# Layer norms' roots behind the products, a centred projection sent out transposed, two head groups in one strip, no spare products among the scores

**Profiler page.** How to read it: one execution, slowest core, us unless ns; L and a number is a source line. 1 busy time by engine, 2 the same in 40 slices (tenths; PEclk the granted TensorE clock), 3 DMA queues, 4 the chain that set the end, 5 groups by cost and what they waited for, 6 DMA issues and landing times.

```text
span 79.7 us, 1931 instructions; the slowest of 8 cores (78.9 to 79.9 us)
## 1 busy us (share of the span) xinstructions
PE 68.5 (86%) x613; PEld 49.2 (62%) x613; DVE 49.4 (62%) x125; ACT 36.8 (46%) x68; POOL 18.0 (23%) x42
## 2 busy tenths in 40 slices
PE   0995899979999889768899999999999989699650
PEld 0322753367788666426799998899999535253430
DVE  3134248967794048453878698817895677599750
ACT  0710114056827841792535536936794822524720
POOL 5136799002109921542000000000000003300000
PEclk9999999999999999999999999999999999999999
DMA  0879899976989699897199999989400000000002
GB/s 0 164 177 297 232 290 187 239 151 47 225 279 279 173 304 286 212 310 230 68 283 218 308 285 301 238 338 228 183 4 0 0 0 0 0 8 0 0 0 58
DMA packets 5387, 13.15 MB, mean 165 GB/s; under 512 B 785, under 2 KB 1634, under 8 KB 5378
## 3 DMA queue, kind: packets, MB, share of 16 engines
q1 hardware_dynamic: 5090, 12.71, 60.0%
q10 hardware_dynamic: 288, 0.33, 1.6%
HBM read 12.92 MB, written 0.11 MB: 163 GB/s over the span
## 4 chain that ended last, share of the span: by engine, by line
PE 57%; DVE 19%; issue 9%; POOL 5%; DMA 4%; ACT 2%; DVEq 1%; POOLq 0%; ACTq 0%
PE banks L714 20%; PE banks L725 10%; PE banks L547 5%; DVE nm L829 4%; DMA xs<-x 4%; PE banks L589 3%; PE banks L562 2%; PE banks L530 2%; PE banks L582 2%; POOL ends L352 2%; PE banks L578 2%; POOL ends L353 2%; PE banks L786 1%; PE banks L766 1%; PE banks L571 1%
## 5 line engine op out<-in xcount | busy, mean ns | idle before, releaser
L589 PE MATMUL banks<-onesb 128*128 128x512 bf16 x51 | 15.0, 423 | 2.0 <-POOL keys L307 1.9
L714 PE MATMUL banks<-xT,ffn_sb 128*128 128x112 f32 x128 | 15.7, 276 | 0.0
L714 PEld LDWEIGHTS banks<-xT,ffn_sb 128*128 128x128 f32 x128 | 15.3, 192 | 0.3
L829 DVE TENSOR_REDUCE nm<-banks 112x2 f32<-112x974 f32 x8 | 9.3, 1170 | 2.3 <-PE banks L547 2.2
L404 ACT ACTIVATE probsT<-banks 125x896 f32<-125x896 f32 x8 | 7.1, 917 | 7.3 <-PE banks L562 7.3
L589 PEld LDWEIGHTS banks<-onesb 128*128 128x128 bf16 x51 | 5.2, 106 | 7.9 <-issue 5.0
L725 PE MATMUL banks<-ffn_sb,hT 128*112 128x256 f32 x36 | 9.4, 383 | 0.2 <-issue 0.2
L943 DVE SCALAR_TENSOR_TENSOR xs<-banks,gsg,xs 112x256 f32<-112x256 f32 x16 | 7.7, 480 | 1.0 <-PE banks L725 0.2
L547 PE MATMUL banks<-keys,queries 32*112 32x487 f32 x32 | 7.3, 604 | 0.4 <-DVE queries L855 0.4
L380 POOL TENSOR_TENSOR rs<-rsum,cst_sb 112x1 f32<-112x1 f32 x1 | 0.6, 605 | 29.4 <-DVE u L1026 29.4
L562 PE MATMUL banks<-shifted,turned_keys 32*125 32x112 f32 x128 | 7.0, 277 | 0.0
(11 more groups left out here) (170 smaller groups left out, 101.7 us busy)
## 6 DMA issues: line engine op xcount, KB each, us to landing
ffn_sb<-ffn SPq DMA_DIRECT2D x9, 512.0 KB, 5.3
ffn_sb<-ffn SPq DMA_DIRECT2D x9, 256.0 KB, 5.5
w_sb<-w SPq DMA_DIRECT2D x4, 512.0 KB, 7.8
rows_sb<-rows SPq DMA_DIRECT2D x1, 784.0 KB, 8.4
vraw<-vctx SPq DMA_DIRECT2D x1, 384.0 KB, 8.5
keys<-kctx SPq DMA_DIRECT2D x2, 187.5 KB, 5.8
win_sb<-win SPq DMA_DIRECT2D x1, 257.0 KB, 5.3
wqk_sb<-wqk ACTq DMA_DIRECT2D x1, 256.0 KB, 5.6
```

The source lines that it names most:

```text
L589: mm(bank(to), onesb[:, 0:128], onesb[:, :], start=True, stop=True)
L714: last = mm(bank(b % 3)[:, i * T:(i + 1) * T], ffn[:, b, at:at + HID], from_[:, k * T:(k + 1) * T], start=k == 0, stop=k == 1)
L829: v.tensor_reduce(nm[0:T, g, 2 * h:2 * h + 2, row], PS[0:T, 2 * h:2 * h + 2, 0:KEYS], AX.X, ALU.max, negate=True).then_inc(s["max_dve"], 1)
```

**Timings so far.**

| what | value |
|---|---|
| time, median of 3 runs (lowest to highest) | 81.68 us (81.65 to 82.42) |
| the profiled execution's own time | 81.83 us |
| its span, slowest core (all cores) | 79.9 us (78.9 to 79.9) |
| TensorE's granted clock, mean of each core | 1.0 on seven, 0.994 on one |
| busy, share of the span: PE, DVE, ACT, POOL | 86%, 62%, 46%, 23% |
| stretch 10 to 16 us: PE, DVE, ACT busy | 5.78, 4.48, 1.27 us of 6.00 |
| stretch 16 to 23 us: PE, DVE, ACT busy | 6.34, 5.21, 4.25 us of 7.00 |
| stretch 33.6 to 39 us (second layer norm): PE, DVE, ACT busy | 4.34, 2.73, 3.86 us of 5.40 |
| stretch 39 to 62 us (experts): PE, DVE, ACT busy | 22.76, 17.52, 13.13 us of 23.00 |
| stretch 62 to 79.7 us (the rest): PE, DVE, ACT busy | 12.81, 11.45, 6.71 us of 17.70 |
| bytes moved, mean rate | 13.15 MB, 165 GB/s |

**Task.**

```python
def layernorm(x): return (x - mean(x)) / sqrt(var(x) + 1e-5)

x = x + tanh(g_xattn[0]) * attention(layernorm(x), ctx)       # 16 heads of 16
x = x + tanh(g_ffn[0])   * experts(layernorm(x))
x = x + tanh(g_xattn[1]) * depool(layernorm(x), ctx, mask)
x = x + tanh(g_ffn[1])   * bitnet_ffn(layernorm(x))

def attention(x, context):      # keys: 375 of the context, 112 own
    q, k, v = split(x @ w_qkv.T)
    k, v = concat([ctx_k, k]), concat([ctx_v, v])
    return softmax(q * D**-0.5 @ k.T) @ v @ w_proj.T + b_proj

def experts(x):                 # 16 experts of width 128, top 4, one shared of 256
    g = sigmoid(x @ gate_w.T); combine = top-4 of g, normalised
    routed = sum_e combine[e] * (silu(x @ win[e]) * (x @ vin[e])) @ wout[e]
    return routed + (silu(x @ ws_in) * (x @ vs_in)) @ ws_out

def depool(x, patches, lens):   # rmsnorm, W_in, and a decaying scan of the patches
    ...

def bitnet_ffn(x):              # 8-bit activations, ternary weights, gelu between
    return bitlinear(gelu(bitlinear(x, W1, b1)), W2, b2)
```

**Modification.**

- Both layer norms of the first block centre first; the centred rows are transposed and multiplied by the weights without their root. The roots are laid out along the tokens by one product with a diagonal and applied to keys and queries as these leave the banks. The third and fourth group of heads use rows scaled by VectorE.
- The first two groups of heads share one strip of keys, the last two the other.
- The weights of the projection are centred (ScalarE sums them, GpSimd subtracts), and the projection is computed transposed; the added rows go back by two transposes. The mean left out is put back near the end by four products of one column.
- The first two pairs of experts are computed from rows without the root.
- The weight preparation (`win`, absolute sums, rounding, clipping), the order of the transfers, `down` against `up`, and the numbers of spare products are moved or changed.
- The last group's exponentials are split by keys, not by heads.

```diff
--- before.py
+++ after.py
...
-(WARM_FIRST, WARM_X0, WARM_S, WARM_X1, WARM_GATE, WARM_LAST, WARM_X2, WARM_WIN, WARM_X3, WARM_W1,
- WARM_H, WARM_W2) = (10, 3, 2, 2, 2, 1, 2, 2, 8, 2, 14, 1)
+(WARM_FIRST, WARM_X0, WARM_Q, WARM_LAST, WARM_X2, WARM_WIN, WARM_X3, WARM_W1,
+ WARM_H, WARM_W2) = (7, 3, 2, 1, 2, 2, 4, 2, 14, 1)
...
-ROUND_AT = {3: (0,), 4: (1, 2), 5: (3,), 6: (4, 5), 7: (6,)}
-CLIP_AT = {5: (0,), 6: (1,), 7: (2,)}
+ABS_AT = {0: ((0, 1),), 5: ((1, 0), (1, 1))}
+ROUND_AT = {3: (0, 1), 4: (2, 3), 7: (4, 5), 8: (6,)}
+CLIP_AT = {5: (0,), 6: (1,), NB: (2,)}
...
+            sp.dma_start(win[:, :], win_in).then_inc(in_win, 16)
+            sp.dma_start(vraw[:, :, :], vctx).then_inc(in_v, 16)
...
+            g.memset(nm[:, :, :, :], 0.0).then_inc(s["nm_zero"], 1)
+            g.memset(wproj[:, :, :], 0.0).then_inc(s["wp_zero"], 1)
             pool.wait_ge(in_cst, 16)
             pool.wait_ge(s["stat_dve"], 1)
             root(0, moments[0:T, 0, 7:8])
-            pool.wait_ge(s["xc"], 1)
-            g.memset(nm[:, :, :, :], 0.0).then_inc(s["nm_zero"], 1)
-            g.memset(wproj[:, :, :], 0.0).then_inc(s["wp_zero"], 1)
-            g.memset(vst[:, 2:4, :, :], 0.0).then_inc(s["vst_zero"], 1)
...
+            def centred(group):
+                pool.wait_ge(s["wps_act"], group + 1)
+                g.tensor_scalar(wproj[:, group, :], wproj[:, group, :], proj_mean[:, group:group + 1], None, ALU.subtract)\
+                    .then_inc(s["wpc_pool"], 1)
+            for group in range(NG):
+                centred(group)
...
+            def exp_last(half):
+                act.wait_ge(s["st_pe"], 6)
+                cols = slice(half * 2 * T, (half + 1) * 2 * T)
+                a.activation(probsT[0:CH, NG - 1, :, cols], PS[0:CH, 4:8, cols], ACT.Exp, scale=DH ** -0.5)\
+                    .then_inc(s["exp_act"], 1)
...
+            def proj_sums(g):
+                act.wait_ge(in_proj, 80)
+                a.activation(w1q[:, g * D:(g + 1) * D], wproj[:, g, :], ACT.Copy, scale=1.0 / D, accum_out=proj_mean[:, g:g + 1])\
+                    .then_inc(s["wps_act"], 1)
...
-            act.wait_ge(s["kq_pe"], 2)
-            a.activation(keys[:, 1, S:KEYS], bank(6)[:, 0:T], ACT.Copy).then_inc(s["kq_act"], 1)
-            act.wait_ge(s["kq_pe"], 3)
-            query_out(1, 4)
+            act.wait_ge(s["kq_pe"], 4)
+            a.activation(keys[:, 1, S:KEYS], bank(4)[:, 0:T], ACT.Copy).then_inc(s["kq_act"], 1)
+            query_out(2, 4)
             query_out(3, 4)
-            act.wait_ge(s["kq_dve"], 2)
-            query_out(2, 5)
+            act.wait_ge(in_win, 16)
+            for k in range(2):
+                at = slice(k * D, (k + 1) * D)
+                last = a.activation(win[:, at], win[:, at], ACT.Copy, scale=win[:, 2 * D + k:2 * D + k + 1])
+            last.then_inc(s["win_act"], 1)
             act.wait_ge(s["v_pe"], 1)
+            act.wait_ge(s["root"], 1)
             act.wait_ge(s["vst_zero"], 2)
-            a.activation(vst[0:T, NCH, :, 0:DH], bank(7)[0:T, 0:D].rearrange("p (h d) -> p h d", d=DH), ACT.Copy)\
-                .then_inc(s["v_own"], 1)
+            a.activation(vst[0:T, NCH, :, 0:DH], bank(7)[0:T, 0:D].rearrange("p (h d) -> p h d", d=DH), ACT.Copy,
+                         scale=rs[0:T, 0, 1:2]).then_inc(s["v_own"], 1)
+            act.wait_ge(s["win_pe"], 1)
+            a.activation(win_mean[:, :], bank(6)[:, 0:D], ACT.Copy, scale=-1.0 / D).then_inc(s["win_out"], 1)
             exp_heads(0, 1)
             exp_heads(0, 0)
-            act.wait_ge(in_pat, 16)
-            a.activation(junk[0:T, 0:DC], patches[0:T, :], ACT.Square, accum_out=psq[0:T, 0:1]).then_inc(s["sq_act"], 1)
+            proj_sums(0)
+            proj_sums(1)
             exp_heads(1, 1)
             exp_heads(1, 0)
+            proj_sums(2)
+            proj_sums(3)
...
-            exp_heads(3, 1)
-            exp_heads(3, 0)
             sums_out(1)
+            exp_last(0)
+            exp_last(1)
             sums_out(2)
...
+            act.wait_ge(s["x1_pe"], 1)
+            act.wait_ge(s["stat_dve"], 2)
+            a.activation(xs[0:T, :], bank(3)[0:T, 0:D], ACT.Copy).then_inc(s["x1_act"], 1)
...
-            for half in range(2):
-                weights_abs(0, half)
-            silu_of(0)
+            act.wait_ge(s["wps_act"], NG)
+            act.wait_ge(s["sq_act"], 1)
+            weights_abs(0, 0)
             act.wait_ge(s["gt_pe"], 1)
-            a.activation(gth[0:T, :], bank(6)[0:T, 0:NE], ACT.Tanh, scale=0.5).then_inc(s["th_act"], 1)
-            for b in range(1, NB):
+            act.wait_ge(s["half_pool"], 1)
+            a.activation(gth[0:T, :], bank(6)[0:T, 0:NE], ACT.Tanh, scale=rs[0:T, 1, 3:4]).then_inc(s["th_act"], 1)
+            for b in range(NB):
                 silu_of(b)
-                if b <= 2:
-                    weights_abs(1, b - 1)
+                for piece in ABS_AT.get(b, ()):
+                    weights_abs(*piece)
                 for step in ROUND_AT.get(b, ()):
                     round_weights(step)
             table(ACT.Gelu)
...
-                last = mm(bank(4)[0:T, 0:D], oT[:, g, :], wproj[:, g, :], start=g == 0, stop=g == NG - 1)
+                pe.wait_ge(s["wpc_pool"], g + 1)
+                for c in range(2):
+                    last = mm(bank(4 + c)[:, 0:T], wproj[:, g, c * 128:(c + 1) * 128], oT[:, g, :],
+                              start=g == 0, stop=g == NG - 1)
                 if g == NG - 1:
                     last.then_inc(s["pj_pe"], 1)
...
-            xc_t(0, 4)
+            xc_t(4)
             keep_warm(WARM_X0, 7)
             pe.wait_ge(s["xT_out"], 1)
+            pe.wait_ge(in_qk[0], 16)
+            heads_of(0, 0, 5, xr).then_inc(s["kq_pe"], 1)
+            roots_of(1, 3)
+            heads_of(0, 1, 6, xr).then_inc(s["kq_pe"], 1)
+            keep_warm(WARM_Q, 2)
             pe.wait_ge(s["pads"], 2)
-            pe.wait_ge(in_qk[0], 16)
-            heads_of(0, 0, 5)
-            heads_of(0, 1, 5).then_inc(s["kq_pe"], 1)
-            pe.wait_ge(in_qk[1], 16)
-            heads_of(1, 0, 6).then_inc(s["kq_pe"], 1)
             pe.wait_ge(in_k[0], 16)
             pe.wait_ge(s["kq_dve"], 2)
             scores(0)
             scores(1)
-            heads_of(1, 1, 4).then_inc(s["kq_pe"], 1)
+            pe.wait_ge(in_qk[1], 16)
+            pe.wait_ge(s["xT_out"], 2)
+            heads_of(1, 0, 4, xT).then_inc(s["kq_pe"], 1)
+            heads_of(1, 1, 4, xT).then_inc(s["kq_pe"], 1)
             own_v()
-            pe.wait_ge(s["kq_act"], 2)
+            nm_t(0)
+            pe.wait_ge(s["kq_dve"], 3)
+            scores(2)
+            scores(3)
+            win_sums()
...
-            keep_warm(WARM_S, 0)
+            pe.wait_ge(s["kq_act"], 3)
             scores(4)
...
-            pe.wait_ge(s["exp_act"], 5)
-            scores_t(3, (2, 3))
             pe.wait_ge(s["exp_act"], 6)
-            scores_t(3, (0, 1))
+            scores_t(3, (2, 3, 0, 1))
...
-            pe.wait_ge(s["win_act"], 1)
-            for k in range(2):
-                last = mm(bank(2)[:, 0:D], ones[:, :], win[:, k * D:(k + 1) * D], start=k == 0, stop=k == 1)
-            last.then_inc(s["win_pe"], 1)
-            keep_warm(WARM_X1, 7)
-            xc_t(1, 3)
-            keep_warm(WARM_GATE, 7)
-            pe.wait_ge(s["xT_out"], 2)
+            pe.wait_ge(s["bound_pool"], 1)
+            mm(bank(7)[0:T, 0:T], bound[0:T, 1:2].broadcast_to([T, T]), tri, start=True, stop=True)\
+                .then_inc(s["cnt_pe"], 1)
+            pe.wait_ge(s["xT_out"], 3)
+            for c in range(2):
+                last = tr(bank(3)[0:T, c * 128:(c + 1) * 128], xr[:, c * T:(c + 1) * T], ident)
+            last.then_inc(s["x1_pe"], 1)
...
-                if b == 1:
-                    pe.wait_ge(s["roots_dve"], 1)
-                if b == 2:
-                    pe.wait_ge(s["win_dve"], 2)
-                from_ = xT if b else xr
+                from_ = xr if b < 2 else xT
...
+            up(0)
             gates()
-            for b in range(1, NB):
+            roots_of(2, 5)
+            up(1)
+            pe.wait_ge(s["xT_out"], 4)
+            up(2)
+            pe.wait_ge(s["x1_act"], 1)
+            down(0)
+            for b in range(3, NB):
                 up(b)
-                down(b - 1)
-                if b == 1:
+                if b <= 4:
+                    down(b - 2)
+                if b >= 4:
+                    down(b - 1)
+                if b == 3:
                     pe.wait_ge(s["th_act"], 1)
                     sum_abs(0)
-                if b == 4:
+                if b == 5:
                     pe.wait_ge(s["ws_dve"], 1)
                     pe.wait_ge(s["u_dve"], 1)
                     pe.wait_ge(s["wdep_pool"], 1)
                     mm(bank(6)[0:T, D:2 * D], wdep[0:T, 4, :], u[0:T, :], start=True, stop=True).then_inc(s["dep_pe"], 1)
+                if b == 6:
```

(138 more changed lines are left out.)

176 lines of the change are left out of this document (82 added, 94 removed).

**Estimate beforehand.** It took the kernel to be bound twice by a serial layer norm and otherwise by TensorE. Its terms: 81.7 - 1.5 (start) - 0.3 (attention) - 2.6 (second norm) + 2.0 (given back) = 79.3 us, between 77.7 and 80.9.

**Outcome.** The edit cost 4.0% of the run time.

The changed kernel took 85.81 us (median of 4 runs, 85.03 to 95.72) against 82.05 us before (4 runs, 81.65 to 82.67): slower, ratio 1.040, 95% interval 1.024 to 1.055. Runs in which one die had fallen behind are left out of every ratio here; where most runs of an experiment were of that kind it has no ratio, and its cores at full clock are read instead. The profiled execution took 85.03 us, with a span of 83.7 us on its slowest core (81.6 to 83.7 over the cores; before 78.9 to 79.9).

A forecast was written before the change was run, and what follows sets the result against it.

The forecast's parts named there:

- The start: Start of the first block: centring before GpSimd's root brings the first scores to about 8.6 us, not 10.07; 1.5 us less.
- Spare products taken out and split exponentials: Attention: the spare products among the scores and the split of the last exponentials give about 0.3 us less.
- The second layer norm: Before the experts: first products up near 34.6 us, not 36.70, and two pairs run without the root; 2.6 us less.
- Given back among the experts: Expert stretch: late rounding of w2, spare and mean's products, and the wait on projected patches add 2.0 us.
- late roundings of `w2`: From the eighth expert pair: two roundings of 1.24 us stand before the ninth SiLU, put 1.5 us late.
- the wait on the patches: Among the experts: the earlier wait on the projected patches may stall TensorE by 0.2 us.
- The mean's four small products: Near the end: these products and a spare product before the last down together add 0.3 us.
- The strongest way to slower: win scaling before the first exponentials and projection centring delay attention 2 us, late rounding costs 3: 82.3 us.

**Why the prediction was wrong.**

**Main cause.** The change makes the kernel slower because it rearranges the preparation of the last weights (`w1` and `w2`: absolute sums, scales, roundings) among the nine pairs of experts. ScalarE works through one list; in it two roundings of `w2` stand ahead of the last pair's SiLU, and behind a scale that VectorE makes late. TensorE waits 1.93 us for that SiLU, 0.84 us in the fifth pair behind roundings of `w1`, and 0.86 us in the seventh, where the sum for `w2` waits until VectorE has read the patches' product. Put alone into the kernel before, this schedule gave 86.26 to 87.80 us in four runs, against 81.81 (ratio 1.055, 1.049 to 1.061). Arranged anew in the changed kernel, all else left as changed, the preparation brought the time to 81.70 us against 81.72 before (0.989, 0.975 to 1.003). The stretch from the projection's end to the last product down shows it on every core of the profiled executions: 29.3 to 29.5 us in the kernel before, 33.1 with the new schedule alone put into it, 31.5 in the changed kernel, 27.5 there with the preparation arranged anew.

- *The start, forecast 1.5 us earlier: wrong in size.* Taking GpSimd's root out of the path works, but the first scores start at 9.44 instead of 10.07, 0.63 us. The transposes are copied out at 6.65, but the products of the keys start only at 7.44, when three spare products end. On four other cores they wait for the transfer of the query and key weights, 0.37 to 1.17 us. The two cores that start first reach the forecast 8.6 (8.40 and 8.54); over all eight the mean is 9.14 against 9.77 before.
- *Spare products taken out and split exponentials, forecast 0.3 us less: wrong way.* From the first scores to the projection's end the kernel takes 24.45 us, 1.03 more. In TensorE's list the transpose of the first maxima now stands before the scores of the second group. It waits for the second maximum, and scores whose queries were ready wait behind it. Eight products of keys and queries stand between these scores too, where four stood before (1.15 us and 0.70). On the timeline, first of the changed kernel (L608 is that transpose, L601 the scores, L900 the maxima), then the maxima of the kernel before (L829):

```profile
10.62 2.25 DVE L900 TENSOR_REDUCE nm<-banks 112x2 f32<-112x974 f32 x2 [0.79 <-PE banks L601]
...
12.99 0.14 PEld L608 LDWEIGHTS banks<-cst_sb,nm 112*128 112x128 f32 x1 [0.94 <-issue]
...
13.24 0.41 PEld L601 LDWEIGHTS banks<-keys,queries 32*112 32x112 f32 x8
...
14.43 2.25 DVE L900 TENSOR_REDUCE nm<-banks 112x2 f32<-112x974 f32 x2 [0.74 <-PE banks L601]
```

```profile
11.26 2.25 DVE L829 TENSOR_REDUCE nm<-banks 112x2 f32<-112x974 f32 x2 [1.33 <-PE banks L547]
...
13.78 1.17 DVE L829 TENSOR_REDUCE nm<-banks 112x2 f32<-112x974 f32 x1 [0.27 <-PE banks L547]
```

  The third maximum starts 3.81 us after the first (10.62 to 14.43), before it was 2.52 (11.26 to 13.78). This is read from the two traces and was not tried alone.
- *The second layer norm, forecast 2.6 us less: right in mechanism, a little large.* From the projection's end to the products up of the second pair it is 4.02 us instead of 6.14, 2.1 less, and it stays so with the preparation rearranged (4.00).
- *Given back among the experts, forecast 2.0 us: this is the step that failed most.* The forecast named the late roundings of `w2` and their late scale, so the mechanism was right, but it put the last SiLU 1.5 us late, with 0.2 for the wait on the patches and 0.3 for the spare and the mean's products. Measured in the stretch from the second pair to the last product down: 4.2 us more. The last SiLU is 2.16 us behind its products instead of 0.16; the seventh pair waits 0.86 and not 0.2; and the roundings of `w1`, two in the fourth pair, hold up the fifth by 0.84, a term that the forecast left out. It followed ScalarE's order for the last pair alone.
- *The clock.* The forecast had none of it. On the slowest core TensorE's granted clock was 0.53 from 65.5 to 67.5 us, behind the 1.93 us wait, and the stretch from the last product down to the end took 15.32 us, where a core at full clock took 14.31 and the kernel before 14.27. So it costs 1.0 us, on two of eight cores of the profiled execution. It is not the main cause: with eight spare products in that wait seven cores kept their clock at 0.992 or more and still spanned 81.7 to 83.6 us, and the time was 86.09. The Trainium skill, "TensorE: Matmul & The Clock Gate", section HAM oscillation, describes a clock that drops while the engine waits for data and asks to arrange the work so that it stays busy; core 2 agrees (0.53 behind 1.93 us of idling), core 6 with a longer one does not (1.00 behind 2.38 us).
- *The mean's four small products, forecast among 0.3 us: nothing.* A full-clock core takes 14.31 us from the last product down to the end, before 14.27; the number of spare products in that stretch changed as well (8 to 4 in one place), so the two are not told apart.
- *The strongest way to slower* was put at the attention, held up by the centring and by ScalarE's extra work, with late rounding costing 3 us. The late rounding was the right half. The other half did not come: GpSimd's centring takes 931 ns a group, 3.7 us in all, but is done by 25.3 us, 5 us before the first product of the projection, and ScalarE still waits for TensorE ahead of its exponentials (1.58 us before the first). The sum of that way was off too: 79.3, with 2 for the attention and the rounding raised from 1.5 to 3, gives 82.8 and not 82.3. The measured 85.81 lies above either.

Added up for the slowest cores: -0.63 + 1.03 - 2.12 + 4.18 + 1.05 = +3.51 us, where the forecast had -2.4. Of these 5.9 us the experts make 2.2, the attention 1.3, the clock 1.05, the start 0.9 and the second layer norm 0.5. So a right figure for the experts alone would have given 81.5 us and not 85.8. The forecast's 4.4 us of gain were 2.8 us, of which the order of the scores takes 1.0 back. With the preparation put right the time is that of the kernel before within its interval. Only in the one execution of four in which every core kept its clock does the rest of the change look worth a little under 1 us: its median core spans 78.55 us, that of the middle run of the kernel before 79.4.

**What to carry to other kernels.**

An engine's side work (weights to be made ready, sums, roundings) is a queue in front of the work that the bottleneck waits for. When the main stage moves, count for each step of the loop what the side engine has ahead of the next result, in its own order, and when the inputs of that side work exist: a step of 1.2 us at the head of the list that waits for a scale costs its wait and its own time. An engine busy for 47% of the span stopped one busy for 82%. The Trainium skill says in "Perfetto Trace Analysis", section Optimizing Scalar/DVE Operations, that a ScalarE or VectorE that isn't saturated but causes bubbles elsewhere may be helped by breaking up instructions; the trace agrees with the premise, the remedy was not tried.

Moving transfers and moving the steps that read them are one change. With the old schedule put back behind the new order of transfers, ScalarE waited up to 3.01 us at a time for w2 on core 0, TensorE then 1.92 us for ScalarE.

**What was not expected.**

The changed kernel and its variants have a wider spread than the kernel before, whose 14 runs beside the experiments have no core above 81.1 us. In the execution profiled with the rearranged preparation, core 2 reached 84.2 us like this (timeline):

```profile
30.36 0.59 PE L625 MATMUL banks<-probsT,vst 125*32 125x112 f32 x16
...
31.26 0.45 PE L632 MATMUL banks<-sums,cst_sb 128*128 128x112 f32 x2 [0.31 <-ACT sums L443]
...
34.87 0.59 PE L625 MATMUL banks<-probsT,vst 125*32 125x112 f32 x16 [3.16 <-issue]
```

TensorE stands for 3.16 us in front of products whose inputs had been there since about 31, with no releaser in the profile ("issue"), and runs at a clock of 0.68 from 34 to 38 us. Core 6 of the same execution stood 1.25 us in the middle of 32 like products at 25.03, and was at 0.50 from 30 to 34. The kernel with the late half of the old schedule had 1.53 us before the same line, the one with more spare products 1.80 us. The kernel before, the kernel before with the new schedule and the changed kernel itself show no such stand on any of their profiled cores.

One thing in the traces goes with it. The DMA rows of each core have a queue q8 of the kind "instruction", which moves 16 KB at a time. In the four stands named here, and in three of 0.98 us (in the kernels with the old schedule, with its early half and with more spare products), TensorE goes on 1.35 to 1.64 us after such a piece has landed; on core 2 above it landed at 33.29, on the cores of that execution that did not stand by 29.0. Six of the seven stand in front of the same product. That points to TensorE waiting for its own instructions; it was read from the traces and not tried, and why the piece came late stays open (the transfers were busy for 0.9 or more of the time in six of the seven, for 0.65 in the other). It isn't needed for the loss, which the cores without it show in full.
